# 32-bit words split in place, a root over two ticks, projections first, and the first layer's bias written by ScalarE

## The edit

Before, a step's centred values lie in one of two buffers `xc` and the halves in one of two buffers `split`, as 64 high halves followed by 64 low ones. Now four buffers `words` hold 32-bit values, which are centred and normalised in place; the upper 16 bits of a word, as they stand, are the high half, and the low half is written over the lower 16 bits, so high and low alternate. ScalarE's copy of the high half is gone. Weight rows and the constant row are ordered to match (this part of the diff is left out).

More low halves go to GpSimd: three of four for the first 20 "z" steps, and every second one of the first three "x" quadrants. Normalising and what follows come a tick later for "z" steps. The ten operations of a root are issued with at least one other operation between two of them. In the last quarter of the "z" projections and before the first contraction, projections come a tick later, stand ahead of the transposes, and the first contraction unit stands behind them.

In "x" steps the product with W_z goes to `ps_w` and to a second bank by turns, and ScalarE writes the 32-bit bias into the bank one step ahead; TensorE's matmul of the bias remains for the first two steps only. The second bank is one of the two that took transposed halves, so "x" transposes have one bank left.

```diff
-Z_LAGS = dict(load=-2, stats=0, centre=1, norm=2, high=2, low=3, turn_x=3, xt=4,
-              col=4, store=5, project=4, gates=5, make=6)
+Z_LAGS = dict(load=-2, stats=0, centre=1, norm=3, low=4, turn_x=4, xt=5,
+              col=5, store=6, project=5, gates=6, make=7)
 X_LAGS = dict(turn=0, turn_out=0, mix=1, load=1, add=2, keep=3, stats=3, root=3, centre=4,
-              norm=4, high=4, low=5, turn_x=6, xt=6, store=7, project=0, gates=0, make=1)
+              norm=4, low=5, turn_x=6, xt=6, store=7, project=0, gates=0, make=1)
...
-LATE_Z_LAGS = dict(Z_LAGS, turn_x=4, xt=5, col=5, store=6)
+LATE_Z_LAGS = dict(Z_LAGS, norm=3, low=4, turn_x=5, xt=6, col=6, store=7)
...
-    "second half": dict(LATE_Z_LAGS, project=0, gates=0, make=1, load=-4),
+    "first of second half": dict(LATE_Z_LAGS, project=1, gates=1, make=2, load=-4),
+    "second half": dict(LATE_Z_LAGS, project=1, gates=1, make=1, load=-4),
...
-    return m < X_BASE and m % 2 == 1 or X_BASE + 3 * STEPS <= m < P_BASE
+    return m < X_BASE and (m % 4 > 0 if m < MASK_FIRST - 2 else m % 2 == 1) or X_BASE <= m < P_BASE and (m % 2 == 1 or m >= X_BASE + 3 * STEPS)
...
-        xc = sb("xc", [P, 2, COLS, C])
-        split = sb("split", [P, 2, COLS, 2, C], BF16)
-        gt = split[:, :, :, :, :].bitcast(F32).rearrange("p b t a c -> p b t (a c)")
+        words = sb("words", [P, WORDS, COLS, C])
+        parts = words[:, :, :, :].rearrange("p n t c -> p n (t c)").bitcast(BF16).rearrange(
+            "p n (t c a) -> p n t c a", c=C, a=2)
+        xc, gt = words[:, 0:2], words[:, 2:4]
...
+        ps_w2 = ps_x[:, 1].bitcast(F32).rearrange("p t c -> p (t c)").rearrange("p (t c) -> p t c", c=C)
+
+        def mixed_in(m):
+            return ps_w2 if m < P_BASE and m % 2 else ps_w[:, :, :]
+
+        def place_of_x(m):
+            return m % 2 if m < X_BASE else 0
...
+        def centred_in(m):
+            return words[:, m % WORDS] if m < P_BASE else xc[:, m % 2]
...
+                elif m >= WORDS:
+                    pool.wait_ge(x_turned, after(min(m - WORDS, P_BASE - 1) if m < P_BASE else P_BASE - 1))
                 else:
-                    pool.wait_ge(*low_by(m - 2))
+                    pool.wait_ge(ones_put, 1)
...
-                g.tensor_tensor(xc[:, h, :, lo:], src[:, :, lo:],
+                g.tensor_tensor(centred_in(m)[:, :, lo:], src[:, :, lo:],
...
             def low(m):
-                h = m % 2
-                pool.wait_ge(high_done, after(m))
-                g.tensor_tensor(split[:, h, :, 1, 1:], xc[:, h, :, 1:], split[:, h, :, 0, 1:],
+                n = m % WORDS
+                pool.wait_ge(normed, after(m))
+                g.tensor_tensor(parts[:, n, :, 1:, 0], words[:, n, :, 1:], parts[:, n, :, 1:, 1],
                                 ALU.subtract).then_inc(low_p, 1)
...
-            def high(m):
-                h = m % 2
-                act.wait_ge(normed, after(m))
-                act.wait_ge(x_turned, after(m - 2))
-                a.activation(split[:, h, :, 0, 1:], normed_of(m)[:, :, 1:], ACT.Copy
-                             ).then_inc(high_done, 1)
+            def put_bias_of(m):
+
+                act.wait_ge(added, after(m - X_BASE - 2))
+                a.activation(mixed_in(m), bz.unsqueeze(1).broadcast_to([P, COLS, C]), ACT.Copy).then_inc(biased, 1)
...
-                             ps_x[:, h].rearrange("p j (g r) -> p j g r", r=GRP), ACT.Copy
+                             ps_x[:, place_of_x(m)].rearrange("p j (g r) -> p j g r", r=GRP), ACT.Copy
...
-                for m in due("high", t):
-                    high(m)
...
+                for m in due("mix", t, "x"):
+                    if X_BASE + 1 <= m < P_BASE - 1:
+                        put_bias_of(m + 1)
...
+            def root_next():
+                pair, n = unfinished.pop()
+                root(pair, n)
+                other_since[0] = False
+                if n < 9:
+                    unfinished.append((pair, n + 1))
+
             def root_in_gap():
-                if unfinished:
-                    pair, n = unfinished.pop()
-                    root(pair, n)
-                    if n < 9:
-                        unfinished.append((pair, n + 1))
+
+                if unfinished and other_since[0]:
+                    root_next()
+                other_since[0] = True
...
-                v.tensor_tensor(normed_of(m)[:, :, lo:], xc[:, h, :, lo:],
+                v.tensor_tensor(centred_in(m)[:, :, lo:], centred_in(m)[:, :, lo:],
                                 root_of(m).unsqueeze(2).broadcast_to([P, COLS, C - lo]),
...
             def low(m):
-                h = m % 2
-                dve.wait_ge(high_done, after(m))
-                v.tensor_tensor(split[:, h, :, 1, 1:], normed_of(m)[:, :, 1:], split[:, h, :, 0, 1:],
+                n = m % WORDS
+                dve.wait_ge(normed, after(m))
+                v.tensor_tensor(parts[:, n, :, 1:, 0], words[:, n, :, 1:], parts[:, n, :, 1:, 1],
                                 ALU.subtract).then_inc(low_v, 1)
...
-                begun_earlier = [pair for pair, n in unfinished]
-                root_in_gap()
...
-                    while unfinished:
-                        root_in_gap()
                     if by_newton(m) and m % 2:
+                        while unfinished:
+                            root_next()
                         unfinished.append((newton_pair(m), 0))
-                        root_in_gap()
+                        other_since[0] = False
+                    root_in_gap()
...
-                while unfinished and unfinished[0][0] in begun_earlier:
-                    root_in_gap()
...
-                pe.wait_ge(added, after(min(o - 1, 4 * STEPS - 1)))
+                pe.wait_ge(added, after(o - 2 if m < P_BASE else 4 * STEPS - 1))
                 if m < P_BASE:
+                    layer, w = 0, w_out[0] if o < 3 * STEPS else w_pairs
                     if o == 0:
 
                         pe.wait_ge(normed, after(X_BASE - 1))
-                    layer, w = 0, w_out[0] if o < 3 * STEPS else w_pairs
-                    mm(ps_w[:, :, :], ones_b[:, :],
-                       bz_rows[:, :].unsqueeze(1).broadcast_to([P, COLS, C]), start=True, stop=True)
+                    if o == 1:
+
+                        pe.wait_ge(xt_done, after(X_BASE - 1))
+                        pe.wait_ge(col_done, after(X_BASE - 1))
+                    if o < 2:
+
+                        mm(mixed_in(m), ones_b[:, :],
+                           bz_rows[:, :].unsqueeze(1).broadcast_to([P, COLS, C]), start=True, stop=True)
+                    else:
+                        pe.wait_ge(biased, o - 1)
                 else:
                     layer, w = 1, w_out[1]
                     pe.wait_ge(scaled, after(m - P_BASE - 1))
                 for n in range(COLS // 2):
-                    last = mm(ps_w[:, 2 * n:2 * n + 2, :], opair_of(m)[:, n, :], w[:, :],
+                    last = mm(mixed_in(m)[:, 2 * n:2 * n + 2, :], opair_of(m)[:, n, :], w[:, :],
                               start=layer == 1, stop=True,
                               skip_group_check=layer == 0)
                 last.then_inc(mixed, 1)
...
-                pe.wait_ge(xt_done, after(m - 2))
-                pe.wait_ge(col_done, after(min(m - 2, X_BASE - 1)))
+                pe.wait_ge(xt_done, after(m - 2 if m < X_BASE else m - 1))
+                pe.wait_ge(col_done, after(m - 2 if m < X_BASE else X_BASE - 1))
                 for n in range(COLS):
-                    last = nc.tensor.transpose(ps_x[:, h, n, :],
-                                               split[:, h, n].rearrange("p a c -> p (a c)"),
+                    last = nc.tensor.transpose(ps_x[:, place_of_x(m), n, :],
+                                               parts[:, m % WORDS, n].rearrange("p c a -> p (c a)"),
                                                ident_b[:, :])
                 last.then_inc(x_turned, 1)
...
-                if unit and unit[0] in VECTOR_MASKS:
+                if unit and unit[0] in VECTOR_MASKS and unit != (0, 0):
                     contract(*unit)
+                ahead = [h for h in due_halves("project", t) if 3 * STEPS <= h < 4 * STEPS]
+                for h in ahead:
+                    project(h)
...
-                    project(h)
+                    if h not in ahead:
+                        project(h)
+                if unit == (0, 0):
+                    contract(*unit)
```

More of the change, by code:

```diff
@@ L30 @@
 RING = 4
+WORDS = 4
 CHUNK_RING = 4
 STAGED = 4
+ONES = 1
 START = 4
@@ L107 @@
     "z in contraction": LATE_Z_LAGS,
-    "second half": dict(LATE_Z_LAGS, project=0, gates=0, make=1, load=-4),
+    "first of second half": dict(LATE_Z_LAGS, project=1, gates=1, make=2, load=-4),
+    "second half": dict(LATE_Z_LAGS, project=1, gates=1, make=1, load=-4),
     "x with chunks": X_LAGS,
     "x in contraction": X_LAGS,
```

(58 more changed lines are left out.)

## What the kernel has to compute

```python
# layer 0
zn = LN(z) * ln_w + ln_b
a = (zn @ W_ap + b_ap) * sigma(zn @ W_ag + b_ag) * mask
b = (zn @ W_bp + b_bp) * sigma(zn @ W_bg + b_bg) * mask
x1 = z + einsum('ikc,kjc->ijc', a, b) @ W_z + b_z
# layer 1
xn = LN(x1) * ln1_w + ln1_b
left = sigma(xn @ left1) * (xn @ left2)
right = sigma(xn @ right1) * (xn @ right2)
p = LN(einsum('sre,kre->ske', left, right)) * ln2_w + ln2_b
out = x1 + (p @ out_w) * sigma(xn @ gate)
```

## Baseline

| | before |
|---|---|
| time, median of 3 | 939.89 us (938.4 to 940.14) |
| the profiled execution's own time | 942.41 us |
| its span in the profile | 940.6 us |
| mean granted TensorE clock | 0.982 |
| busy: PE, PEld | 804.6 us (86%), 771.5 us (82%) |
| busy: DVE, ACT, POOL | 701.3 us (75%), 628.4 us (67%), 584.8 us (62%) |
| DMA | 211.91 MB, mean 225 GB/s |

### One profiled run, no edit

The page is one execution under the profiler, slowest core; times in us unless marked ns, Lnnn a source line. Parts: engine busy times, 40 slices in busy tenths (PEclk is TensorE's granted clock), DMA queues, the critical chain, the costliest instruction groups (busy, mean ns, idle before and its releaser), DMA issues.

```text
span 940.6 us, 25463 instructions
## 1 busy us (share of the span) xinstructions
PE 804.6 (86%) x9308; PEld 771.5 (82%) x9308; DVE 701.3 (75%) x1994; ACT 628.4 (67%) x881; POOL 584.8 (62%) x556
## 2 busy tenths in 40 slices
PE   3665556687998999899999999999999999999776
PEld 3544446686998999888998999899999999989775
DVE  6999998794799859991678878338961897077796
ACT  4999998766575547652567777457754775266675
POOL 4659998683466227631775666527861687088776
PEclk9999999998999999999999999999999999999999
DMA  4336665569998449779566689939971895976676
GB/s 124 92 92 183 192 176 156 192 196 396 335 309 289 124 127 308 249 216 369 184 208 202 213 258 308 336 109 284 304 240 50 246 307 170 330 262 203 218 259 198
DMA packets 154450, 211.91 MB, mean 225 GB/s; under 512 B 10712, under 2 KB 92888, under 8 KB 152280
## 3 DMA queue, kind: packets, MB, share of 16 engines
q1 hardware_dynamic: 153764, 210.21, 70.1%
q10 hardware_dynamic: 564, 0.08, 0.1%
HBM read 126.37 MB, written 83.89 MB: 224 GB/s over the span
## 4 chain that ended last, share of the span: by engine, by line
PE 37%; DVE 21%; DMA 12%; issue 12%; POOL 9%; ACT 6%; SPq 2%; DVEq 0%; POOLq 0%; ACTq 0%
PE bank L1367 15%; DVE stats L1105 6%; PE ps_w L1407 6%; DMA xin<-in_x_dram 5%; DMA xin<-x 4%; DVE xc L1187 4%; PE bank L1347 3%; PE ps_t L1389 3%; POOL rstd L783 3%; PE bank L1348 3%; DVE rhs L1070 2%; PE ps_x L1418 2%; POOL xin L813 2%; POOL xc L800 2%; DMA xt<-xt 2%
## 5 line engine op out<-in xcount | busy, mean ns | idle before, releaser
L1367 PE MATMUL bank<-rhs,lhs 128*128 128x128 f32 x1536 | 228.2, 282 | 11.3 <-issue 5.5
L1367 PEld LDWEIGHTS bank<-rhs,lhs 128*128 128x128 f32 x1536 | 201.2, 197 | 12.8 <-issue 10.8
L783 POOL TENSOR_TENSOR rstd<-var,minus_half 128x8 f32<-128x8 f32 x112 | 194.8, 1739 | 8.8
L800 POOL TENSOR_TENSOR xc<-xin,stats 128x504 f32<-128x504 f32 x128 | 138.5, 1082 | 60.9 <-DVE split L1194 58.7
L781 POOL TENSOR_TENSOR var<-stats,c_eps 128x8 f32<-128x8 f32 x112 | 34.1, 305 | 166.7 <-DVE stats L1105 166.4
L1418 PE MATMUL ps_x<-ident_b,split 128*128 128x128 bf16 x1024 | 81.0, 224 | 64.2 <-DVE split L1194 38.6
L886 ACT ACTIVATE sig<-bank 128x512 f32<-128x512 f32 x192 | 114.1, 610 | 30.1 <-PE bank L1348 29.8
L1105 DVE BATCH_NORM_STATS2 stats<-xin 128x6 f32<-128x128 f32 x512 | 119.0, 284 | 11.8 <-DMA xin<-in_x_dram 11.6
L1418 PEld LDWEIGHTS ps_x<-ident_b,split 128*128 128x128 bf16 x1024 | 65.7, 100 | 74.5 <-DVE split L1194 43.4
L924 ACT ACTIVATE xt<-ps_x 128x1024 bf16<-128x1024 bf16 x96 | 98.7, 1028 | 41.1 <-PE ps_x L1418 39.3
L1407 PE MATMUL ps_w<-w_out,opair 128*128 128x128 f32 x832 | 114.1, 280 | 11.5 <-ACT opair L908 11.5
(11 more groups left out here) (151 smaller groups left out, 2219.4 us busy)
## 6 DMA issues: line engine op xcount, KB each, us to landing
chunk<-xt SPq DMA_DIRECT2D x80, 512.0 KB, 4.8
xin<-in_x_dram SPq DMA_DIRECT2D x128, 256.0 KB, 3.5
xt<-xt SPq DMA_DIRECT2D x64, 512.0 KB, 5.2
x<-xin SPq DMA_DIRECT2D x64, 256.0 KB, 4.5
xin<-x SPq DMA_DIRECT2D x64, 256.0 KB, 4.9
out_dram<-xin SPq DMA_DIRECT2D x64, 256.0 KB, 4.5
spill<-lhs SPq DMA_DIRECT2D x8, 1024.0 KB, 8.6
chunk<-xcol SPq DMA_DIRECT2D x16, 512.0 KB, 4.9
```

The costliest lines, as they stand in the source:

```text
L783: g.tensor_tensor(rstd[:, m % 2], var[:, m % 2], minus_half[:, :], ALU.pow).then_inc(rooted, 1)
L800: g.tensor_tensor(xc[:, h, :, lo:], src[:, :, lo:], stats[:, m % 4, :, 1:2].broadcast_to([P, COLS, C - lo]), ALU.subtract).then_inc(centre ...
L1367: last = mm(bank[:, n], operand_of(q // 4, "lhs", kh)[:, c, :], operand["rhs"][:, kh, c, :], start=kh == 0, stop=kh == HALVES - 1)
```

## On the chip

The kernel now needs 0.91% less time.

| | before | after |
|---|---|---|
| time, median of 4 | 939.14 us (937.31 to 940.14) | 932.71 us (931.17 to 933.72) |
| the profiled execution's own time, span | 942.41 us, 940.6 us | 931.17 us, 929.3 us |
| busy PE, DVE, ACT, POOL (us) | 804.6, 701.3, 628.4, 584.8 | 789.2, 685.6, 595.3, 616.7 |

The measured ratio is 0.9909 (95% interval 0.9884 to 0.9935), so the gain is clear of the noise, though under 1%; by the medians it is 6.4 us, where 20 us were forecast. The two profiled executions lie 11 us apart, nearly twice the medians' difference, so a stage's gain, which is read here from single executions, has to be weighed against the medians.

A forecast was written before the change was run, and what follows sets the result against it. TensorE was taken as nearly full where the first layer's output is added, ScalarE and VectorE in the input stage's layer norm. 940 - 16 (bias matmul) - 4 (input stage) = 920 us, range 906 to 934.

The forecast's parts named there:

- the bias matmul: Stages adding the first layer's output: 62 of TensorE's 64 bias matmuls go to ScalarE, 23.5 us, of which 16 us return.
- the later tick: Input stage: one more tick of lag before the contraction takes back some of the small help from earlier centring; no size.
- The prediction's tick for these steps: Quadrant inside a contraction: 11 steps in 40 us make a tick of 3.64 us; TensorE would need 3.26 us after.
- An engine that is nearly full: TensorE in the stages adding the first layer's output: busy 37.28 of 40, 36.66 of 40 and 15.00 of 15 us.
- GpSimd level with TensorE in the contraction's quadrant: Inside a contraction: GpSimd's 2.70 us a tick plus half a 1.16 us low gives 3.28 us, against TensorE's 3.26 us.
- The input stage, "I give 4 us": Input layer norm, about 190 us: ScalarE loses its high-half copies, VectorE stands right behind; 4 us gained, first steps' lows included.
- The way to the other side: Strided low writes double GpSimd's 1.16 us, setting ticks in and after the contraction's quadrant; ScalarE waits: 948 us; slower 0.09.

## Looking back

### Why the prediction was wrong

The forecast was 920 us; the measured 932.71 us lies in its range (906 to 934), near the slow end, and on its side, but the gain is 6.4 us instead of 20. The term that was to bring most of it, the bias matmul, brought 1 to 3 us.

The main cause of the gain that was measured is one that the sum did not hold: the order in which TensorE takes the last projections of the input stage. The prediction had put down the later tick there as a small loss. With these projections put behind the transposes again and all else left as changed, the kernel took 937.19 us, so 4.5 of the 6.4 us hang on that order. In single executions the stretch from the 49th to the 64th sigmoid took 29.12 us before, 23.43 us in the changed kernel and 29.34 us with that order undone, where transposes that wait for low halves on VectorE stand in front of the projections. Of the last 5.9 us, 2.6 us are longer waits of TensorE and 3.3 us longer matmuls: the granted clock was 1.00 (2.4 GHz) with the order and 0.83 without it (partly at 1.2 GHz; 0.88 before). TensorE waited 4.0 us in that stretch with the order and 6.6 us without; that the waits brought the clock down was not tested.

1. **The term of the sum that failed: the bias matmul, "62 x 0.379 = 23.5 us", of which 16 us were to come back.** With the bias back on TensorE the changed kernel took 933.87 us, ratio 0.9938 to before, beside 0.9909: 1.2 us by the medians, 2.7 us by the ratios. The size was wrong first: 0.379 us is how long one matmul lasts, but they overlap, and from its start to the next matmul's start it is 0.22 us, 62 of them 13.4 us. Leaving the bias out of the kernel before, with nothing in its place, moved steps that wait for TensorE from 3.83 to 3.62 us apart, by 0.21 us, and the whole from 940.94 to 933.39 us, about half of the 16 us. The prediction's tick for these steps, 3.64 us from eleven bias matmuls in 40 us, was too short as well.

2. **"An engine that is nearly full" was read as the engine that sets the tick.** TensorE was busy 92% of the second quadrant's window, and leaving the bias out altogether changed twelve steps there from 46.17 to 46.00 us: VectorE, busy 15.62 of 16 us, sets that tick, and moving every second low half off it is what took them to 44.38 us; with these lows back on VectorE they took 45.94 us. In the last quadrant a step takes 6.09 us with the bias on TensorE, on ScalarE or nowhere. Only inside the contraction is a gain from the bias matmul clear (1.7 us over eight steps where nothing else was changed); in the first quadrant 1.3 to 1.7 us were measured, but kernels with the same steps differ there by up to 2 us.

3. **GpSimd level with TensorE in the contraction's quadrant.** The mechanism was right, its size not: 3.28 us a step were forecast for GpSimd and 3.71 us measured, where TensorE alone would allow 3.62. With the lows back on VectorE the steps come 3.62 us apart. One part of the miss is the inverse root that GpSimd computes as a power, 1.97 us instead of 1.64 in the changed kernel: it began while VectorE's product of words and roots, with both operands in SBUF, had 0.48 us to run. In all traces the powers that began so were long (217 of 217), and the others were not (678 of 679). No run moved that product alone.

4. **The input stage, "I give 4 us".** At the first sigmoid behind the first contraction the changed kernel led by 6.55 us, so the term is not far off, but by luck: the parts are others. VectorE was rightly named as standing right behind ScalarE, but its work was taken as unchanged. The normalised values that VectorE halves had been in PSUM; in the words they are in SBUF, and between 70 and 150 us a low half took 1268 ns instead of 672. Thirteen of them cost 7.7 us and ate what the missing copies and the spread root freed: 32 projection halves took 91.91 us instead of 90.65. That PSUM was the reason is shown from both sides: the kernel before with these values in SBUF took 949.47 us (ratio 1.0126), with lows of 1378 ns, and the changed kernel with PSUM put back had lows of 728 ns and did the 32 halves in 85.38 us. Its time, 931.03 us, hardly moved, because the copy this needs made the next stage wait. The other parts are 3.8 us of lead that stood before this stretch began, at the 17th sigmoid, and the 5.7 us of the order above, less 1.7 us around the first contraction.

5. **The way to the other side,** strided 16-bit writes that double the low half on GpSimd, did not come: 1136 ns after, 1160 before.

What stays open: how the root's spreading by itself pays; what made the 3.8 us at the 17th sigmoid, which all five traces with the changed kernel's first steps have (62.7 to 63.6 us against 66.9 to 67.4), the lows moved to GpSimd there and the missing copies being candidates; and why the first six steps inside the contraction took 17.55 us in the changed kernel instead of 21.42. Of these 3.9 us, 1.3 us are one step of the trace before at a granted clock of 0.50. The changed kernel with the bias on TensorE took 17.47 us there, so the lead does not need ScalarE's bias; the second bank is a candidate, but it was not tried alone, and the kernel before without the bias, which has no second bank, came to 18.59 us.

### What to carry to other kernels

Price a matmul that is taken away by the distance from its start to the next start, not by its mean duration, and give it back only in stages whose steps wait for TensorE; where VectorE was busy 15.62 of 16 us, it gave nothing. Before data move from PSUM to SBUF, look at which two-operand instructions of VectorE now read SBUF twice beside a busy GpSimd. In an engine that works in order, work that is ready belongs ahead of work that waits: undoing that one move cost 4.5 us here, putting the bias matmuls back 1.2 us. And look at the granted clock of a stretch before a difference is put down to waits alone.

### What the runs showed of the hardware

The same subtraction on VectorE, 128 x 504, took 672 ns with one operand in PSUM beside GpSimd's mask products, 671 to 678 ns with both operands in SBUF and nothing beside it on GpSimd, and 1378 ns with both in SBUF while GpSimd multiplied masks. GpSimd's products stayed at 1273 ns in that kernel, where they started first, and rose to 1513 ns in the mean in the changed one, where every second one started while VectorE's low half ran (1.74 against 1.27 us): the one that starts second is held up.

GpSimd's power over 128 x 8 took 1.64 us, and 1.97 us when it began with 0.48 us left of a VectorE instruction that reads SBUF twice; with 0.48 us left of one that reads an operand from PSUM it took 1.64 us.

A 512-column 16-bit matmul at a granted clock of 1.00 lasted 379 ns, but the next matmul started 0.22 us after its start.
